# Search rounds of a top-k threshold moved beside the similarities in front of a batch, and two transposes moved ahead in TensorE's order

## What was changed

Of the six rounds for batch b+2 four are done in steps 7, 8 and 9 of the loop of batch b (2, 1 and 1), right behind its similarities, on both engines; the four of batch 1 come in front of the loop. The other two, the pick and the rank, the statistics and the mask are in steps 0, 1 and 2. TensorE turns A of b+1 in front of the last up product, and the normed rows of b+1 in front of the last down product. GpSimd makes the sigmoid before the blend. The squares of the experts' weights (their sum of squares sets a scale) and the splits of the experts' weights into two fp16 parts get other steps.

```diff
--- before.py
+++ after.py
@@ -231,15 +231,15 @@
             return list(range(NT - n)), list(range(NT - n, NT))
 
 
-        AT_STEP = [1, 2, 1, 2]
-        PICK_STEP, MASK_STEP = len(AT_STEP) - 1, len(AT_STEP)
+        TAIL = {SC + 1: (0, 1), SC + 2: (2,), SC + 3: (3,)}
+        HEAD = (4, 5)
         POOL_ROWS, ACT_ROWS = (0, 1), (2, 3)
 
         STEPS = SC + NT
 
 
-        EARLY_SQUARES = 10
-        SQUARES = [None] * EARLY_SQUARES + [(0, s) for s in (6, 7, 7, 8, 8, 9)]
+        EARLY_SQUARES = 9
+        SQUARES = [None] * EARLY_SQUARES + [(0, s) for s in (4, 5, 5, 5, 6, 6, 6)]
         assert len(SQUARES) == 2 * E
 
         def squares_at(b, s):
@@ -252,7 +252,7 @@
         LOW_SHARED = 1 + 2 * SC
 
 
-        SPLITS = [(1, s) for s in (6, 7, 8)] + [(2, s) for s in (6, 7, 8)] + [(3, s) for s in (0, 1, 2, 3, 4, 5, 6, 7, 8, 8)]
+        SPLITS = [(1, s) for s in (3, 4, 5)] + [(2, s) for s in (3, 4, 5)] + [(3, s) for s in (0, 1, 2, 3, 4, 5, 6, 7, 8, 8)]
         assert len(SPLITS) == 2 * E
 
         def split_at(b, s):
@@ -268,9 +268,6 @@
 
         def sim_bank(b, t):
             return HG0 + t if b == 1 else t
-
-        def halving_range(s):
-            return range(sum(AT_STEP[:s]), sum(AT_STEP[:s + 1])) if s < len(AT_STEP) else []
 
         def act_found(b):
             return sum(len(split_tiles(c)[1]) for c in range(b + 1))
@@ -482,8 +479,8 @@
                     norm(1)
                 if b + 1 < B:
                     put_entries(b + 1)
+                    sigmoid(b + 1)
                     blend(b + 1)
-                    sigmoid(b + 1)
                     add_a(b + 1)
                     normed(b + 1)
                 if b + 2 < B:
@@ -678,11 +675,15 @@
             normed(0)
             turn_z(0)
             keep_sims(1)
+            for i in range(HEAD[0]):
+                count(1, i)
             for b in range(B):
                 if b == B - 1:
                     act.wait_ge(sm("lg_shifted"), 1)
                     act.activation(rt[:, 1, :], rt[:, 0, :], ACT.Exp).then_inc(sm("lg_exp"), 1)
                 for s in range(SC + NT):
+                    if s == 0 and b + 1 < B:
+                        count(b + 1, HEAD[0])
                     if s < SC:
                         if s == SC - 1 and b + 2 < B:
                             keep_ctx(b + 2)
@@ -690,20 +691,23 @@
                         if s == SC - 1 and b + 2 < B:
                             keep_query(b + 2)
                     if b + 1 < B:
-                        for i in halving_range(s):
-                            count(b + 1, i)
-                        if s == MASK_STEP:
+                        if s == 0:
+                            count(b + 1, HEAD[1])
+                        if s == 1:
                             tanh(b + 1)
                         if s == SC:
                             normed(b + 1)
-                    if s == SC + 1 and b + 2 < B:
-                        keep_sims(b + 2)
+                        if s == SC + 2:
+                            turn_z(b + 1)
+                    if b + 2 < B:
+                        if s == SC + 1:
+                            keep_sims(b + 2)
+                        for i in TAIL.get(s, ()):
+                            count(b + 2, i)
                     for g in squares_at(b, s):
                         square_expert(g)
                     for g in split_at(b, s):
                         high_expert(g)
-                if b + 1 < B:
-                    turn_z(b + 1)
 
 
             def silu_e(j, par):
@@ -1107,6 +1111,9 @@
             low_shared(1)
             low_z(0)
             logits(0)
+            start_halving(1)
+            for i in range(HEAD[0]):
+                halve(1, i)
             for b in range(B):
                 if b == B - 1:
                     route_a()
@@ -1117,9 +1124,9 @@
                             spread_squares(1)
                         if b == 0 and s + 2 < SC:
                             low_shared(s + 2)
+                        if s == 0 and b + 1 < B:
+                            halve(b + 1, HEAD[0])
                         hidden(b, s)
-                        if s == 0 and b + 1 < B:
-                            start_halving(b + 1)
                     else:
                         if b == B - 1 and s == 7:
                             place_pairs()
@@ -1130,14 +1137,21 @@
                         if s == SC + 1 and b + 2 < B:
                             sim_stats(b + 2)
                         add_y(b, s - SC)
+                        if s == SC + 1 and b + 2 < B:
+                            start_halving(b + 2)
+                        if s == SC + 2 and b + 1 < B:
+                            low_z(b + 1)
+                        if b + 2 < B:
+                            for i in TAIL.get(s, ()):
+                                halve(b + 2, i)
                     if b + 1 < B:
-                        for i in halving_range(s):
-                            halve(b + 1, i)
-                        if s == PICK_STEP:
+                        if s == 0:
+                            halve(b + 1, HEAD[1])
                             pick(b + 1)
+                        if s == 1:
+                            pick_rank(b + 1)
+                        if s == 2:
                             stats1(b + 1)
-                        if s == MASK_STEP:
-                            pick_rank(b + 1)
                             mask(b + 1)
                     else:
                         if s == 1:
@@ -1150,7 +1164,7 @@
                             invert(c)
                         if s == 5:
                             route_f()
-                    if 2 * E - 1 in squares_at(b, s):
+                    if (b, s) == (0, SC + 2):
                         sum_squares(1)
                     if (b, s) == (1, 1):
                         scale(1)
@@ -1158,7 +1172,6 @@
                         if not on_pool(b, s):
                             low_expert(g)
                 if b + 1 < B:
-                    low_z(b + 1)
                     logits(b + 1)
 
             def e_step(s, par):
@@ -1332,16 +1345,18 @@
                             pe.wait_ge(sm("squares_spread"), 2)
                         if s == SC - 1 and b + 2 < B:
                             turn_ctx(b + 2)
+                        if s == SC - 1 and b + 1 < B:
+                            turn_a(b + 1)
                         shared_up(b, s)
                         if s == SC - 1 and b + 2 < B:
                             query(b + 2)
                         if (b, s) == (1, 0):
                             cross_squares(1)
                     else:
-                        if s == SC and b + 1 < B:
-                            turn_a(b + 1)
                         if b == 0 and s == SC:
                             pe.wait_ge(sm("sw2_in"), 32)
+                        if s == STEPS - 1 and b + 1 < B:
+                            turn_z(b + 1)
                         if s == STEPS - 1 and b + 2 < B:
                             pe.wait_ge(sm("q_done"), b + 3)
                         shared_down(b, s - SC)
```

## The program it belongs to

```python
# attention part, per batch (n = 512, k = int(512 * 0.3) = 153)
sim = einsum('bhnd,bhmd->bnm', Q, K) / (sqrt(d) * H)
threshold = top_k(sim, k)[0][:, :, -1:]
A = sigmoid(sim) * (sim >= threshold)
A = (A + swapaxes(A, -1, -2)) * 0.5
x = x + (1 - gamma) * layernorm(x) + gamma * A

# expert part, on z = layernorm(x), all 2048 rows
scores = softmax(z @ gate_w.T); topk_w, topk_idx = top_k(scores, 2); topk_w /= sum(topk_w)
y_all = einsum('eti,eih->eth', silu(z @ w1[e]) * (z @ w3[e]), w2[e])      # 8 experts, inner width 352
y = sum of the two chosen experts' rows, weighted
shared = silu(z @ sw1) * (z @ sw3) @ sw2                                  # inner width 704
x = x + y + shared
```

## Baseline

| | |
|---|---|
| median of 3 runs | 672.1 us (669.18 to 673.93) |
| the profiled execution, its time / span | 670.4 us / 668.7 us |
| TensorE busy | 563.2 us (84%) |
| VectorE busy | 328.5 us (49%) |
| ScalarE busy | 233.4 us (35%) |
| GpSimd busy | 249.9 us (37%) |
| chain that ended last | TensorE 68%, VectorE 15%, GpSimd 5%, issue 3% |

### One profiled run, no edit

How to read it: one execution, slowest core, us unless ns; L and a number is a source line. 1 busy time by engine, 2 the same in 40 slices (tenths; PEclk the granted TensorE clock), 3 DMA queues, 4 the chain that set the end, 5 groups by cost and what they waited for, 6 DMA issues and landing times.

```text
span 668.7 us, 9441 instructions
## 1 busy us (share of the span) xinstructions
PE 563.2 (84%) x2707; PEld 310.6 (46%) x2708; DVE 328.5 (49%) x748; ACT 233.4 (35%) x478; POOL 249.9 (37%) x362
## 2 busy tenths in 40 slices
PE   6626893989849896598969889999999999999990
PEld 3513442344323442334435456565665656566550
DVE  2889488723885448855798423223232232322220
ACT  1898482264521454234650212122121211212110
POOL 2557009600293003810550424344443444444332
PEclk9857796998959999599979999999999999999996
DMA  8981130121001110014050344434344443444332
GB/s 292 369 327 44 36 123 8 64 80 62 1 0 63 71 56 0 0 63 150 1 173 1 114 146 78 80 65 83 72 78 79 68 89 63 78 78 71 71 37 42
DMA packets 31115, 56.45 MB, mean 84 GB/s; under 512 B 2280, under 2 KB 12776, under 8 KB 31088
## 3 DMA queue, kind: packets, MB, share of 16 engines
q0 software_dynamic: 8736, 20.45, 17.4%
q1 hardware_dynamic: 20240, 34.62, 14.6%
q10 hardware_dynamic: 2112, 1.05, 0.5%
HBM read 37.24 MB, written 18.87 MB: 84 GB/s over the span
## 4 chain that ended last, share of the span: by engine, by line
PE 68%; DVE 15%; POOL 5%; issue 3%; DMA 2%; ACT 2%; POOLq 0%; DVEq 0%; ACTq 0%
PE ps L1372 21%; PE ps L1389 14%; PE ps L1300 13%; PE ps L1289 11%; DVE junk L795 3%; PE ps L1312 2%; POOL room L428 2%; PE ps L1381 2%; DVE room L814 2%; POOL arena L452 1%; DMA out<-room,ridx 1%; PE ps L1262 1%; DVE arena L933 1%; PE ps L1222 1%; PE ps L1307 1%
## 5 line engine op out<-in xcount | busy, mean ns | idle before, releaser
L1372 PE MATMUL ps<-w_sb,room 128*128 x936 | 146.0, 312 | 2.7 <-DVE room L1084 2.7
L1372 PEld LDWEIGHTS ps<-w_sb,room 128*128 128x128 f16 x936 | 91.2, 98 | 68.8 <-issue 24.6
L1289 PE MATMUL ps<-arena 128*128 128x512 f16 x528 | 121.2, 393 | 0.4 <-DVE wnorm L899 0.3
L1389 PE MATMUL ps<-arena,room 128*128 (+1 forms) x234 | 106.8, 593 | 0.0
L711 ACT ACTIVATE room<-ps,scl 128x352 f32<-128x352 f32 x39 | 21.6, 554 | 212.6 <-PE ps L1372 212.6
L1300 PE MATMUL ps<-sw_sb,arena 128*128 128x512 f32 x192 | 93.7, 634 | 0.0
L1170 DVE SCALAR_TENSOR_TENSOR room<-ps,scl,room 128x352 f32<-128x352 f32 x39 | 22.8, 584 | 132.4 <-ACT room L711 132.4
L521 POOL DMA_INDIRECT out<-room,ridx x39 | 62.5, 1602 | 62.9 <-DVE room L1179 62.1
L1289 PEld LDWEIGHTS ps<-arena 128*128 128x128 f16 x528 | 52.8, 101 | 65.4 <-issue 7.7
L508 POOL DMA_INDIRECT room<-z_rows,gidx x39 | 40.8, 1047 | 60.2 <-PE ps L1312 57.7
L1179 DVE TENSOR_SCALAR room<-ps,room 128x512 f32<-128x512 f32 x39 | 29.3, 750 | 66.7 <-PE ps L1389 62.2
(11 more groups left out here) (204 smaller groups left out, 724.6 us busy)
## 6 DMA issues: line engine op xcount, KB each, us to landing
w_sb<-in_L_ffn_w SPq DMA_DIRECT2D x16, 704.0 KB, 7.2
arena<-in_x SPq DMA_DIRECT2D x4, 1024.0 KB, 10.3
z_rows<-room SPq DMA_DIRECT2D x4, 1024.0 KB, 4.3
out<-arena SPq DMA_DIRECT2D x4, 1024.0 KB, 4.3
arena<-in_L_ffn_w SPq DMA_DIRECT2D x8, 512.0 KB, 4.9
w_sb<-in_L_ffn_sw SPq DMA_DIRECT2D x2, 1408.0 KB, 9.8
arena<-in_L_ffn_w SPq DMA_DIRECT2D x8, 192.0 KB, 5.2
sw_sb<-in_L_ffn_sw SPq DMA_DIRECT2D x1, 1280.0 KB, 15.8
```

The lines of the kernel that those rows point to most:

```text
L1289: ins = pe.matmul(bank(HG0 + 2 * (c % 2) + a), w, zT[b % 2][:, hz, k, :], start=(k == 0 and hw == hz), stop=(k == KC - 1 and hw == 1))
L1372: ins = pe.matmul(bank(EH + 2 * par + a)[:, 0:FI], zgT[par][:, hz, k, :], w13_v[:, bass.ds(e + E * a, 1), k, hw, :].rearrange("p a i -> p ...
L1389: ins = pe.matmul(bank(EY + par), hgT[par][0:m, c, :], w2_v[0:m, bass.ds(e, 1), c, :].rearrange("p a n -> p (a n)"), start=(c == 0), stop= ...
```

## Expected

The threshold search was taken to keep TensorE idle 45.7 us in the loops of batches 0 to 2; gains per batch summed to 45 us, less 4 for VectorE queueing, giving 631 us, range 620 to 646.

## On the chip

Run time went down by 5.8%.

| | before | after |
|---|---|---|
| median | 671.1 us (4 runs) | 633.0 us (4 runs, 630.8 to 634.2) |
| ratio after / before, 95% interval | | 0.9425 (0.9378 to 0.9471) |
| profiled execution, time / span | 670.4 / 668.7 us | 630.8 / 629.0 us |
| TensorE busy | 563.2 us (84%) | 554.3 us (88%) |
| VectorE / ScalarE / GpSimd busy | 328.5 / 233.4 / 249.9 us | 328.9 / 234.2 / 257.0 us |

The account below looks back on a forecast made before the run.

Parts of the forecast that it names:

- TensorE stands 45.7 us: Loops of batches 0, 1 and 2: TensorE idle 45.7 us, nearly all after the last up products and before the gate product.
- some 12: Turning of A: of its 25.9 us of waits, some 12 belong to batch 0 and stay.
- its time for the mask: Counted from the gate, mask at about 26 us: rounds 4, pick 3.5, rank 5, statistics 3.2, mask 3.5, hidden products and waits 7.
- The gate's wait under the last down product: Loop end: the rows' turning and its eviction pass under the last down product; the gate product's four waits were 11.6 us.
- A turned ahead of the last up product: After five up products, about 26 us, A can be turned with 1 to 3 us of waiting.
- Batch 2 was put at 58 us: Batch 2's stretch should shrink from 78.0 to 58 us.
- Batch 0 was to give about 8: Batch 0 gives only about 8 us: rounds in front hold VectorE for 8 us and hidden products come late.
- it was put at 65 us: Batch 1's stretch should shrink from 81.6 to 65 us.
- taken off 4 for queueing on VectorE: 4 us taken off the summed gain of 45 for queueing on VectorE.
- about 80% busy: VectorE becomes about 80% busy with the rounds beside the down products; before, it was busy for 50 us of a loop of 80.

## Looking back

### Why the prediction was right, and which of its terms were off

**What bound the kernel: right.** The prediction said that in front of the experts TensorE stands 45.7 us because the search for the thresholds ends too late. The measured gain is made of just that. The loops of the three batches lost 39.3 us of the span's 39.7. Within them the three waits named (query product, turning of A, gate product) went from 45.4 us to 0, while 14.5 us of other waits came up. TensorE's granted clock in these loops was 0.87 to 0.90 and is 0.92 to 1.00, and its busy time in the whole kernel fell by 8.9 us with the same 2707 matmuls. One reading was off without touching the sum: of the wait for A in the kernel before, 10.5 us belong to batch 0 and not some 12; the longest single wait, 12.6 us, lay in the loop of batch 2.

**The main cause: the mask is ready early.** The mask is what A is made with, and TensorE needs it to turn A. In batch 2's loop it was ready 27.2 us after the start instead of 46.7; the prediction had put it at 26. With all of the change but both transposes at their old places the kernel took 648.4 us, 22 us less than the kernel before; with the transposes alone, and the search where it was, 672.9 us, no gain. What makes the mask early has two halves: the four rounds beside the down products, and GpSimd's sigmoid in front of its blend. The rounds are worth little without the sigmoid: with only these two GpSimd steps exchanged back the kernel took 663.9 us, so 31 of the 38 us were gone. The chain is rank, tanh, sigmoid, mask; the blend waits for statistics that VectorE makes behind the rank, and a blend in front of the sigmoid pulls them into the chain. This price belongs to the changed kernel, as the change itself put the statistics behind the rank; in the kernel before they stand in front of it, and the sigmoids begin only 1.9 us after the first tanh is done (191.3 against 189.4 in batch 1). From that and from the 4.39 us that the sigmoids take there, against 3.05 in the kernel after, I estimate that GpSimd's new order alone would have given the kernel before 2 to 3 us in each loop; it wasn't tried, nor were the statistics back in front of the rank. The prediction named the sigmoid as a part of what holds TensorE, but gave GpSimd's new order no term at all: its time for the mask came out because it silently took the sigmoids as never late, and that is luck as far as its own terms go.

**The gate's wait under the last down product: right in kind, too small in size.** The prediction had the rows' turning pass under the last down product; the trace before showed 8.7 us of these waits in the three loops. With this part alone put back the kernel took 645.7 us, 12.7 more, or 4.2 in each of three loops. Between the two profiled executions the span grew by 14.8 us: 9.2 are the wait itself (3.9 to 13.1), 3.8 are longer busy time of TensorE (558.1 against 554.3), and the rest are other waits. The longer busy time fits a lower clock behind each gap: in batch 2's loop of that run the first four up products took 22.14 us, in the kernel after 20.88.

**A turned ahead of the last up product: worth nothing.** The prediction let A be turned there with 1 to 3 us of waiting and took the sum from it, without asking whether the place matters. It doesn't: with A turned behind that product again the kernel took 633.5 us instead of 633.0. The join has the whole first down product (5.5 us) to finish in. In the kernel before, with both transposes moved ahead and nothing else, TensorE stands 15 us in front of A while an up product that it could have done waits behind it; A alone was not moved there.

**Loop by loop.** Batch 2 was put at 58 us and took 56.1. Batch 0 was to give about 8 and gave 5.9: the four rounds in front of it hold VectorE and ScalarE, and hidden products came late, as predicted, with 1.4 to 2.4 us of wait in front of three up products and 2.0 in front of the turning of the context. The step that failed is batch 1: it was put at 65 us and took 70.1. The prediction treated its down products as free of waits, counted VectorE's list alone, and gave no term to the splits of the experts' weights that the change moves into that loop's last up products.

The trace has three parts. First, about 6 us of waits of TensorE: 2.55 and 1.22 for hidden products, and 2.32 in front of the similarities, which wait for the join. Second, 3.0 us at a low clock: behind that last wait the eight similarities took 6.68 us instead of 3.70 in batch 0. Third, VectorE stood 3.85 us at a short copy in front of round five, which no term of the prediction had; with the copy moved behind the round the loop took 69.0 us, so that is about one of the five.

```profile
148.81 0.16 DVE L903 COPY wnorm<-ps 128x1 f32<-128x1 f32 x1 [3.85 <-PE ps L1251]
```

The join stands between GpSimd's chain (blend, then addition of A) and the splits on VectorE. GpSimd in batch 1's loop, with a split of VectorE below:

```profile
170.51 0.64 POOL L442 TENSOR_SCALAR sc<-mv 128x4 f32<-128x4 f32 x1 [4.92 <-DVE mv L782]
...
173.60 1.78 POOL L446 TENSOR_SCALAR sc<-sc 128x4 f32<-128x4 f32 x1
...
175.81 4.39 POOL L449 TENSOR_SCALAR arena<-arena,sc 128x512 f32<-128x512 f32 x4
180.17 6.33 POOL L436 TENSOR_TENSOR arena<-arena,room 128x512 f32<-128x512 f32 x4
```

```profile
173.63 1.68 DVE L931 SCALAR_TENSOR_TENSOR w_sb<-w_sb,scl 128x1408 f16<-128x1408 f32 x1
```

The chain begins with the last statistics, takes 16.0 us, and the last join follows at 186.6. In batch 0's loop, which has no splits, the same chain took 12.1 us (105.1 to 117.2), and the similarities did not wait; the small step L446 took 0.23 us there and takes 1.78 beside the split. In other runs the collision went the other way: with the copy moved GpSimd's addition took 4.94 us, but the last split 4.69, and with A turned late that split took 5.83, and both times the join began only behind it. In the kernel before, where the splits stand in later steps, each of them took 1.68. So the moved splits are the likeliest cause of the wait in front of the similarities; a run with the splits alone at their old steps wasn't made, and this cause is read from the traces and not shown by an experiment.

**The sum.** The prediction's three loops were to give 8, 16.6 and 20 us and gave 5.9, 11.5 and 21.9, which is 5.3 less together. It had taken off 4 for queueing on VectorE, which happens to cover most of that, so 631 stands against 633.0. That the two cancel is luck. VectorE was to become about 80% busy and became 73% (41.1 of 56.1 us in batch 2's loop).

### What to carry to other kernels

Work on one engine's gap from the chain that ends it, and count every engine's place in that chain: the same rounds moved forward were worth 38 us with GpSimd's sigmoid in front and 8 us behind a blend that waits for something else. A transpose moved ahead of a product can pay only when its input is already there: with the search where it was, the two moved transposes turned overlap into waiting and gave nothing (672.9 us), and even with the input there the turning of A gave nothing, while the rows' turning gave 12.7 us. And where an in-order list is filled up (VectorE from 46.8 us of 78.0 to 41.1 of 56.1), read the waits behind it for the new releaser: here the hidden products and the join took over from the mask. Small pieces of work that are moved out of the way, as the splits here, can land beside another engine's critical chain.

### What the runs showed of the hardware that was not expected

VectorE and GpSimd slowed each other in some instructions when they worked at once, which no term of the prediction had. In the kernel before, two low parts of the shared weights took 1.41 us; in the kernel after the same two instructions fell into GpSimd's `put_entries` (86.7 to 92.1) and took 3.27:

```profile
81.41 1.41 DVE L922 SCALAR_TENSOR_TENSOR arena<-w_sb,scl,arena 128x512 f16<-128x512 f32 x2
```

```profile
89.40 3.27 DVE L926 SCALAR_TENSOR_TENSOR arena<-w_sb,scl,arena 128x512 f16<-128x512 f32 x2
```

A count with one input (L818) took 0.74 us beside the same `put_entries`, as elsewhere. The longest case is a split of the experts' weights: at most 1.69 us in all ten cases of the kernel before, 5.83 us beside GpSimd's addition in the kernel with A turned late:

```profile
181.12 5.83 DVE L931 SCALAR_TENSOR_TENSOR w_sb<-w_sb,scl 128x1408 f16<-128x1408 f32 x1 [1.15 <-ACT w_sb L651]
```

GpSimd's side grows too: the four pieces of the blend took 3.05 us before and 4.39 in batch 1 after, beside hidden products and splits of the weights on VectorE. The Trainium skill, "GPSIMD Engine Reference", section 1 (Specifications), says that GpSimd's interfaces to SBUF are shared with VectorE, with contention where a VectorE instruction has two SBUF inputs; the low parts and the splits above have two, and the trace agrees.

The clock of TensorE can be lost behind short gaps too. In batch 1 TensorE stood from 185.0 to 187.3, and in the 6.7 us behind it the granted clock was 0.55, so mostly at 1.2 of its 2.4 GHz; in the down products of batch 2, which follow no gap, it was 1.00:

```profile
187.30:194.00 6.70, 6.65 (x9) 2.85 (x10) 6.10 (x15) 1.42 (x2) 3.06 (x6) 0.55 0.01 1
244.40:261.00 16.60, 16.60 (x38) 6.31 (x37) 12.00 (x17) 3.26 (x5) 12.15 (x13) 1.00 0.00 0
```

The Trainium skill, "TensorE: Matmul & The Clock Gate", Part 1, puts it as "the default state is throttled, and activity releases the throttle"; these two rows agree with it. The length of a gap alone doesn't tell: in the same kernel 24 up products took 7.04 us behind a wait of 1.96 us and again behind one of 2.36, but 5.35 us behind one of 2.55.
